# Causal attention of a decoder stage: 32-row score matmuls, decay through an identity product, probabilities normalized before their transposes, output made transposed in four column groups

## The chip, the cores and the metric

The kernel runs on one core of one Trainium2 chip. The metric is the device time of one execution in microseconds (us): 1625.27 us as the median of three runs (1624.49 to 1626.12).

## The reference, cut to what matters

The program is a decoder of two layers on x, 16 sequences of 128 tokens and 256 features. Each of six stages normalizes x, computes a branch and adds it to x. The change concerns the fourth: causal self-attention with a decay that is linear in distance.

```python
def _L1_attn_ref(x, q_w, q_b, k_w, k_b, v_w, v_b, o_w, o_b):
    # B, T, D = 16, 128, 256;  H, HD = 16, 16
    Q, K, V = proj_split(q_w, q_b), proj_split(k_w, k_b), proj_split(v_w, v_b)   # (B*H, T, HD)
    S = jnp.einsum('hid,hjd->hij', K, Q) * HD ** (-0.5)
    delta = idx[:, None] - idx[None, :]
    decay = jnp.where(delta < 0, 0.0, -delta.astype(jnp.float32))
    S = jnp.where(delta < 0, -jnp.inf, S) + decay
    C = jax.nn.softmax(S, axis=-1)
    attn = jnp.einsum('hij,hjd->hid', C, V)
    return attn.transpose(...).reshape(B, T, D) @ o_w.T + o_b
x = x + _L1_attn_ref(_layernorm(x, axis=-1), ...)
```

All of it is in float32. K plays the part of the query: rows of the scores are indexed by K, columns by Q.

## The kernel before, in words

The program is a sequence of stages, each in a block of its own with one instruction queue for each engine (TensorE, VectorE, ScalarE, GpSimd, and SyncE for transfers). Queues are in order and hand work over by counting semaphores; a new stage starts when all queues of the last one have ended. The order of the work in each queue is written out by hand. The residual `x` stays in SBUF, and `hT` holds the normalized tokens transposed, which one stage leaves for the next.

`stage4` treats one sequence (a block of 128 tokens) per step. The helper `pipeline(eng, 3, body)` runs `body(i, on)` for i from 0 to 18: steps 0 to 3 and 16 to 18 are written out, steps 4 to 15 are a hardware loop. Within a step, `on[d]` marks the work that is done for block i - d. The 16 heads of 16 features are handled in four quads q of four heads. For a block:

- ScalarE copies the block of `hT` to `hTs` (L1390). TensorE projects queries and keys (`project_qk`, L1564: eight matmuls) and values (`project_v`, L1571: two). ScalarE adds biases (`add_bias`, L1406: four activations).
- GpSimd makes `qm`, the query copy of each head with all rows of other heads set to zero (L1445, two products of 128x1024). So a score matmul uses all 128 rows: `scores`, L1578, one matmul of 512 columns per quad, into two PSUM banks that alternate.
- VectorE adds the decay and the causal mask out of PSUM into `sm` (`decayed`, L1463), reduces the maxima (L1469) and multiplies them by minus the scale (L1475). ScalarE takes 16 exponentials (`exps`, L1397) with scale and bias.
- TensorE transposes the unnormalized probabilities, a quad at a time, into one bank (`transpose_p`, L1585). VectorE copies each quad to `probT` (`copy_pT`, L1480). TensorE weighs `vx`, the values with a column of ones for each head (`weigh`, L1595: 16 matmuls of 17 columns).
- VectorE inverts the sums (L1499) and divides (L1504). TensorE transposes the two halves of the output (L1602), ScalarE copies them (L1412), TensorE projects (`project_y`, L1609: two matmuls), VectorE adds to `x` (L1485).
- The norm for the next stage follows: VectorE statistics (L228, L234, L239), a power on GpSimd (L250), VectorE applies it (L258), two transposes (L264, L265), ScalarE stores into `hT` (L270).

On this engine a float32 matmul is recorded as two MATMUL records with a weight load each; a transpose, and a matmul on F32R operands, as one.

Of the kernel before, what the change touches and what calls it, by code (L numbers as in the profile page):

```python
# [16 lines left out]
F32R = mybir.dt.float32r  # L17
# [32 lines left out]
def build_decoder(nc, A, out, stages=6):  # L50
    with ExitStack() as top:
# [54 lines left out]
        def clear_semaphores(pool, stage):  # L106
            for used in stage_sems[stage]:
# [43 lines left out]
        wo4 = c4(KD * D, "p (k n) -> p k n", k=KD)  # L151
        qk4_bias = c4(4)
# [3 lines left out]
        head_rows = c4(P // HD)  # L156
        loads4 = [(wqk4, A["wqk4"].rearrange("(k p) n -> p k n", p=P)), (wv4, A["wv4"].rearrange("(k p) n -> p k n", p=P)),
                  (wo4, A["wo4"].rearrange("(k p) n -> p k n", p=P)), (qk4_bias, A["qk4_bias"]), (v4_bias, A["v4_bias"]),
                  (o4_bias, A["o4_bias"]), (decay4, A["decay4"]), (head_rows, A["head_rows"])]
# [912 lines left out]
        def stage3(c, blocks):  # L1072
# [11 lines left out]
            spare_at = even_at + 4 * 2720  # L1084
# [266 lines left out]
        def stage4(c, blocks):  # L1351

            sem = sem_maker(4, c)
            s = NormSems(sem)
            w = carver(work)
            HT = P // HD
            VW = HD + 1
            qb = w(KD * P, "p (j t) -> p j t", j=KD)
            kT = w(KD * P, "p (j t) -> p j t", j=KD)
            qm = w(H * P, "p (h t) -> p h t", h=H)  # L1360
            vx = w(H * VW, "p (h e) -> p h e", h=H)
            sm = w(H * P, "p (h t) -> p h t", h=H)
            prob = w(H * P, "p (h t) -> p h t", h=H)
            probT = w(H * P, "p (h t) -> p h t", h=H)
            ao = w(D)
            aoT = w(D, "p (j t) -> p j t", j=KD)
            mx = w(H)
            nmx = w(H)
            rz = w(H)
            b_qk, b_v, b_S, b_pT, b_small, b_pv, b_y = bank[0], bank[1], (2, 3), 4, bank[5], bank[6], bank[7]  # L1370
            copied, qk_ps, qk_sb, q_mask, v_ps, v_sb = sem("hTs"), sem("qk"), sem("qk_sb"), sem("q_mask"), sem("v"), sem("v_sb")
            S_ps, S_decayed, S_max, S_neg, S_exp = sem("S"), sem("S_decayed"), sem("S_max"), sem("S_neg"), sem("S_exp")
            pT_ps, pT_sb, pv, z_inv, ao_sb = sem("pT"), sem("pT_sb"), sem("pv"), sem("z_inv"), sem("ao")
            aoT_ps, aoT_sb, y_ps = sem("aoT"), sem("aoT_sb"), sem("y")
            setup, x_bias = sem("setup"), sem("x_bias")
            quad = lambda q: slice(QUAD * q, QUAD * q + QUAD)
            block = blocks.enter_context(nc.Block())

# [5 lines left out]
            def _(act):  # L1384
                wait_weights(act, 4)

                def stage_h(n):
                    act.wait_ge(qk_ps, n)
                    act.wait_ge(v_ps, n)
                    nc.scalar.activation(hTs[:, :, :], hT[:, :, ds(n * P, P)], ACT.Copy).then_inc(copied, 1)  # L1390

                def exps(n, q):
                    wait_past(act, pT_ps, NQ * n + q - 3)
                    act.wait_ge(S_neg, NQ * n + q + 1)
                    for h in range(QUAD):
                        g = QUAD * q + h
                        a = nc.scalar.activation(prob[:, g, :], sm[:, g, :], ACT.Exp, bias=nmx[:, g:g + 1], scale=HD ** -0.5)  # L1397
                    a.then_inc(S_exp, 1)

                def add_bias(n):  # L1400
                    act.wait_ge(qk_ps, n + 1)
                    act.wait_ge(S_ps, NQ * n)
                    act.wait_ge(q_mask, 2 * n)
                    for j in range(2 * KD):
                        dst = qb[:, j, :] if j < KD else kT[:, j - KD, :]
                        a = nc.scalar.activation(dst, b_qk[:, j * P:j * P + P], ACT.Identity, bias=qk4_bias[:, j:j + 1])  # L1406
                    a.then_inc(qk_sb, 1)

                def copy_aoT(n):
                    act.wait_ge(aoT_ps, n + 1)  # L1410
                    act.wait_ge(y_ps, n)
                    nc.scalar.activation(aoT, b_small[:, 0:D].rearrange("p (j t) -> p j t", j=KD), ACT.Copy).then_inc(aoT_sb, 1)  # L1412

                def body(i, on):
                    if on[0]:
                        stage_h(i)
                    if on[0]:
                        add_bias(i)
                    if on[1]:
                        exps(i - 1, 3)  # L1420
                    if on[3]:
                        norm_store(act, s, i - 3, b_small)
                    if on[2]:
                        copy_aoT(i - 2)
                    if on[0]:
                        exps(i, 0)
                    if on[0]:
                        exps(i, 1)
                    if on[0]:
                        exps(i, 2)  # L1430
                pipeline(act, 3, body)

            @block.gpsimd
            def _(pool):
                clear_semaphores(pool, 3)
                wait_weights(pool, 4)

                def body(i, on):
                    if on[3]:
                        norm_rstd(pool, s, i - 3)  # L1440
                    if on[0]:
                        pool.wait_ge(qk_sb, i + 1)
                        pool.wait_ge(S_ps, NQ * i)
                        for j in range(KD):
                            nc.gpsimd.tensor_tensor(qm[:, j * HT:(j + 1) * HT, :], qb[:, j, :].unsqueeze(1).to_broadcast([P, HT, P]),  # L1445
                                                    head_rows.unsqueeze(2).to_broadcast([P, HT, P]), ALU.mult).then_inc(q_mask, 1)
                pipeline(pool, 3, body)
# [956 lines left out]
```

## Time and profile before

| | value |
|---|---|
| median of three runs | 1625.27 us (1624.49 to 1626.12) |
| the profiled execution's own time | 1619.2 us |
| its span in the profile | 1617.4 us |
| stage 4, from its first ScalarE copy to its last | 746.7 to 986.0 us |
| TensorE busy over the span | 1433.8 us |
| VectorE, ScalarE, GpSimd busy | 1027.2, 749.5, 617.7 us |
| mean granted TensorE clock | 0.952 |

PE is TensorE's matmuls, PEld its weight loads, which overlap them. DVE is VectorE, ACT ScalarE, POOL GpSimd, SP SyncE. The start of a record is measured and its duration includes the way through the array, so the pace of TensorE is read from start to start. In a timeline, neighbours of the same kind are merged into one row with a count. "PEclk" is the granted TensorE clock as a share of full speed.

### The profile page before, as it was taken

The page shows a single profiled execution, that of the slowest core. Times are in us where ns is not written, and L with a number is a line of the kernel's source. Part 1 is how long each engine was busy: PE and PEld are TensorE (multiplying, and loading weights), DVE is VectorE, ACT ScalarE, POOL GpSimd, SP SyncE. Part 2 cuts the span into 40 slices and gives each one's busy share as a digit, 9 for nine tenths or more (in the row PEclk, how much of TensorE's full clock was granted, in tenths as well). Part 3 has the DMA queues.
Part 4 walks back from the last instruction along what each step waited for, and adds up shares of the span by engine and source line. Part 5 has one row for each costly group of instructions (what it writes and reads, how often), then busy time and mean ns, then how long its engine had stood idle before and what let it go on. Part 6 is the DMA issues. An engine that isn't in the chain of part 4 may idle for free. (4 is left out here: it accounts for less than half of the span.)

```text
span 1617.4 us, 28968 instructions
## 1 busy us (share of the span) xinstructions
PE 1433.8 (89%) x8134; PEld 1144.0 (71%) x8134; DVE 1027.2 (64%) x3467; ACT 749.5 (46%) x2166; POOL 617.7 (38%) x608
## 2 busy tenths in 40 slices
PE   4887999999999997996999997399999999986693
PEld 2564777777777776785777775388888888775582
DVE  4796687887878776685777772145554555454254
ACT  3343566566665665563555543145455444411230
POOL 3342566666666662453333320022222221206353
PEclk9999999999999999998999997699999999978797
DMA  7002000000000001003000005500000000002455
GB/s 257 1 0 82 4 6 4 6 4 5 5 5 5 3 5 35 0 1 131 2 0 0 0 0 145 203 8 5 5 6 5 6 5 6 3 1 82 133 162 201
DMA packets 55817, 62.19 MB, mean 38 GB/s; under 512 B 4944, under 2 KB 51152, under 8 KB 55248
## 3 DMA queue, kind: packets, MB, share of 16 engines
q1 hardware_dynamic: 51920, 50.95, 9.6%
q0 software_dynamic: 3840, 10.56, 1.8%
q8 instruction: 27, 0.44, 0.1%
q14 instruction: 30, 0.25, 0.0%
HBM read 48.84 MB, written 19.04 MB: 42 GB/s over the span
## 5 line engine op out<-in xcount | busy, mean ns | idle before, releaser
L1882 POOL TENSOR_TENSOR work<-work 128x512 f32<-128x512 f32 x64 | 66.5, 1039 | 347.9 <-DVE work L1846 347.9
L1790 ACT ACTIVATE work<-work 128x128 f32<-128x128 f32 x256 | 99.6, 390 | 174.8 <-DVE work L1838 174.8
L911 DVE CUSTOM_DVE_ANT_0 work<-work 128x128 f32<-128x128 f32 x512 | 133.3, 315 | 58.7 <-ACT work L854 46.8
L1826 DVE TENSOR_TENSOR work<-bank,work 128x512 f32<-128x512 f32 x64 | 44.3, 692 | 151.3 <-PE bank L1733 151.3
L872 ACT ACTIVATE work<-bank,work 128x128 f32<-128x128 f32 x256 | 113.7, 454 | 53.9 <-DVE work L951 53.9
L1723 PE MATMUL bank<-hT,work 128*128 (+1 forms) x1024 | 126.1, 277 | 0.5 <-ACT work L1778 0.5
L1756 PE MATMUL bank<-work 128*128 128x256 f32 x512 | 122.3, 382 | 1.5 <-ACT work L1797 1.5
L820 PE MATMUL bank<-work 128*128 128x256 f32 x512 | 121.2, 380 | 0.7 <-ACT work L879 0.7
L1723 PEld LDWEIGHTS bank<-hT,work 128*128 128x128 f32 x1024 | 120.7, 194 | 0.7 <-ACT work L1778 0.7
L779 PE MATMUL bank<-ident,work 128*128 128x128 f32 x768 | 106.0, 274 | 10.2 <-POOL work L1053 6.5
L773 PE MATMUL bank<-wq_high_and_h 128*128 128x512 f32 x256 | 106.0, 495 | 0.0
L1733 PEld LDWEIGHTS bank<-work 128*128 128x128 f32 x512 | 62.8, 193 | 59.6 <-ACT work L1783 27.6
L779 PEld LDWEIGHTS bank<-ident,work 128*128 128x128 f32 x768 | 87.6, 141 | 22.9 <-issue 19.5
L1756 PEld LDWEIGHTS bank<-work 128*128 128x128 f32 x512 | 92.3, 190 | 13.3 <-ACT work L1797 3.1
L250 POOL TENSOR_TENSOR rstd<-var,neg_half 128x1 f32<-128x1 f32 x64 | 37.5, 586 | 166.6 <-DVE var L239 166.6
L1048 POOL TENSOR_TENSOR work<-work,neg_half 128x4 f32<-128x4 f32 x64 | 67.5, 1054 | 86.9 <-DVE work L923 86.9
L820 PEld LDWEIGHTS bank<-work 128*128 128x128 f32 x512 | 92.3, 190 | 11.5 <-ACT work L879 1.6
L1043 POOL TENSOR_TENSOR work<-work 128x512 f32<-128x512 f32 x64 | 66.6, 1040 | 83.6 <-DVE work L957 83.6
L1733 PE MATMUL bank<-work 128*128 128x128 f32 x512 | 72.9, 286 | 27.7 <-DMA work<-in_ctxT 26.1
L1397 ACT ACTIVATE work<-work 128x128 f32<-128x128 f32 x256 | 80.1, 394 | 32.3 <-DVE work L1475 31.7
L1058 POOL TENSOR_TENSOR work<-work,neg_half 128x4 f32<-128x4 f32 x64 | 73.8, 1154 | 19.9 <-DVE work L934 19.7
L865 ACT ACTIVATE work<-bank,arena_even 128x512 f32<-128x512 f32 x64 | 44.0, 687 | 68.2 <-PE bank L779 68.2
(281 smaller groups left out, 3581.5 us busy)
## 6 DMA issues: line engine op xcount, KB each, us to landing
h_rows<-in_pad_rows SPq DMA_DIRECT2D x1, 6240.0 KB, 24.6
work<-h_rows SPq DMA_DIRECT2D x12, 520.0 KB, 3.8
x_resid<-in_x SPq DMA_DIRECT2D x4, 512.0 KB, 5.6
arena_even<-in_L_xattn_Wq SPq DMA_DIRECT2D x1, 2048.0 KB, 11.6
arena_even<-in_L_xattn_Wo SPq DMA_DIRECT2D x1, 2048.0 KB, 19.6
work<-in_ctxT SPq DMA_DIRECT2D x32, 64.0 KB, 1.8
work<-in_ctx SPq DMA_DIRECT2D x32, 64.0 KB, 1.8
arena_odd<-in_L_ffn_w_gate_up SPq DMA_DIRECT2D x1, 2048.0 KB, 8.4
```

What stands on the lines that cost most here:

```text
L773: m = nc.tensor.matmul(bank[b_q][:, :], hp[:, part, k, :], wt[:, k, q * T4:(q + 1) * T4], start=(j == 0), stop=(j == len(terms) - 1))
L779: t = nc.tensor.transpose(bank[ps][:, h * P:h * P + P], src[:, h, :], ident[:, :])
L820: m = nc.tensor.matmul(b_y[:, 0:D], oT[:, q % 2, h, :], fold[:, QUAD * q + h, :], start=(q == 0 and h == 0), stop=(q == NQ - 1 and h == QU ...
L872: a = nc.scalar.activation(prob[:, q % 2, h, :], bank[b_S][:, h * P:h * P + P], ACT.Exp, bias=nmx[:, g:g + 1], scale=rq[:, g:g + 1], accum ...
L911: t = nc.vector.tensor_tensor_reduce(junk[:, h, :], v, v, 1.0, 0.0, ALU.mult, ALU.add, ssq[:, QUAD * q + h:QUAD * q + h + 1])
L1048: nc.gpsimd.tensor_tensor(rk[:, quad(q)], msq_k[:, quad(q)], neg_half[:, 0:QUAD], ALU.pow).then_inc(k_r, 1)
L1058: nc.gpsimd.tensor_tensor(rq[:, quad(q)], msq_q[:, quad(q)], neg_half[:, 0:QUAD], ALU.pow).then_inc(q_r, 1)
L1397: a = nc.scalar.activation(prob[:, g, :], sm[:, g, :], ACT.Exp, bias=nmx[:, g:g + 1], scale=HD ** -0.5)
L1723: m = nc.tensor.matmul(bank[b_proj][:, h * P:h * P + P], fold_qk[:, k, QUAD * q + h, :], hT[:, k, ds(n * P, P)], start=(k == 0), stop=(k = ...
L1733: m = nc.tensor.matmul(bank[b_S][:, h * P:h * P + P], qT[:, q % 2, h, :], ctxT, start=True, stop=True)
L1756: m = nc.tensor.matmul(b_y[:, 0:D], oT[:, q % 2, h, :], fold[:, QUAD * q + h, :], start=(q == 0 and h == 0), stop=(q == NQ - 1 and h == QU ...
L1790: a = nc.scalar.activation(prob[:, q % 2, h, :], prob[:, q % 2, h, :], ACT.Exp, bias=nmx[:, g:g + 1], scale=scale, accum_out=z[:, g:g + 1])
```

## The change

The attention of stage 4 is written anew.

- The decay and the causal mask, cast to F32R, come into PSUM through TensorE: an identity product of 512 columns opens each of four score banks. Four banks hold the scores of a block, where two alternated.
- Scores: for each quad of rows of 32 partitions and each half j, one matmul with 32 rows and 256 columns accumulates on top. The query copies come straight from ScalarE (`add_bias`: two activations for keys, four for queries with scale and bias that are zero for the other head). GpSimd's masking and the copy `hTs` are gone; projections read `hT`.
- The exponentials read PSUM. VectorE reduces the maxima with `negate`, and reduces sums of the probabilities; `invert` makes reciprocals for half a block. GpSimd multiplies the probabilities by them (`scale_p`, four products of 128x512), before the transposes.
- Copies of transposes: quads 0 and 2 on VectorE, 1 and 3 on ScalarE.
- Weighing: the values (16 features padded with zeros to 32) are the weights, and the transposed probabilities are streamed (128 columns). Each of four heads writes 32 partitions of one bank, so the output comes transposed; one ScalarE copy of 128x512 follows. The output weight is padded with zero rows to four chunks, and `project_y` has four matmuls.
- The values' projection and the output share a bank, and so do the query and key projections and the norm transposes. All 20 steps are written out; the hardware loop is gone. The decay constant is scaled to the scores after their scale.

The diff, cut to its core:

```diff
-            b_qk, b_v, b_S, b_pT, b_small, b_pv, b_y = bank[0], bank[1], (2, 3), 4, bank[5], bank[6], bank[7]
+            RG = 32
+            plan_r = nc.alloc_sbuf_tensor_at("decay_parts", [P, P + T4], F32R, offset=work_at)
+            ident_r, decay_r = plan_r[:, 0:P], plan_r[:, P:P + T4]
+            b_qk, b_v, b_S, b_pT, b_oT = bank[0], bank[1], bank[2:6], 6, bank[7]
+            b_h, b_y = b_qk[:, 0:D], b_v[:, D:2 * D]
+            def bodies(body):
+                for i in range(NB + 4):
+                    body(i, [0 <= i - d < NB for d in range(5)])
+            def pT_stored(eng, n, q):
+                wait_past(eng, pT_act if q % 2 else pT_dve, 2 * n + q // 2 + 1)
...
-                        a = nc.scalar.activation(prob[:, g, :], sm[:, g, :], ACT.Exp, bias=nmx[:, g:g + 1], scale=HD ** -0.5)
+                        a = nc.scalar.activation(prob[:, n % 2, g, :], b_S[q][:, h * P:h * P + P], ACT.Exp, bias=nmx[:, g:g + 1])
...
+                    for j in range(KD):
+                        nc.scalar.activation(kT[:, j, :], b_qk[:, (KD + j) * P:(KD + j + 1) * P], ACT.Identity, bias=k4_bias[:, j:j + 1])
+                        for side in range(2):
+                            a = nc.scalar.activation(qm[:, j, side, :], b_qk[:, j * P:j * P + P], ACT.Identity,
+                                                     bias=q_bias[:, 2 * j + side:2 * j + side + 1], scale=head_side[:, side:side + 1])
...
+                def body(i, on):
+                    if on[2]:
+                        copy_oT(i - 2)
+                    if on[3]:
+                        norm_store(act, s, i - 3, b_h)
+                    if on[0]:
+                        exps(i, 0)
+                        exps(i, 1)
+                    if on[1]:
+                        copy_pT(i - 1, 1)
+                    if on[0]:
+                        exps(i, 2)
+                        exps(i, 3)
+                    if i + 1 < NB:
+                        add_bias(i + 1)
+                    if on[1]:
+                        copy_pT(i - 1, 3)
...
+                def scale_p(n, q):
+                    pool.wait_ge(z_inv, 2 * n + q // 2 + 1)
+                    v = prob[:, n % 2, quad(q), :]
+                    nc.gpsimd.tensor_tensor(v, v, rz[:, quad(q)].unsqueeze(2).to_broadcast([P, QUAD, P]), ALU.mult).then_inc(scaled, 1)
...
+                    nc.vector.tensor_reduce(nmx[:, quad(q)], b_S[q][:, :].rearrange("p (h t) -> p h t", h=QUAD), AX_X, ALU.max,
+                                            negate=True).then_inc(S_neg, 1)
+                    nc.vector.tensor_reduce(z[:, quad(q)], prob[:, n % 2, quad(q), :], AX_X, ALU.add).then_inc(z_sum, 1)
...
+                def scores(n):
+                    pe.wait_ge(setup, 3)
+                    for q in range(NQ):
+                        wait_past(pe, S_exp, NQ * (n - 1) + q + 1)
+                        nc.tensor.matmul(b_S[q][:, :], ident_r, decay_r, start=True, stop=False)
+                    pe.wait_ge(qk_sb, n + 1)
+                    for j in range(KD):
+                        for q in range(NQ):
+                            rows = slice(q * RG, q * RG + RG)
+                            m = nc.tensor.matmul(b_S[q][:, 2 * j * P:2 * (j + 1) * P], kT[rows, j, :],
+                                                 qm[rows, j, :, :].rearrange("p s t -> p (s t)"), start=False, stop=(j == KD - 1))
...
+                        m = nc.tensor.matmul(b_oT[h * RG:h * RG + RG, q * P:q * P + P],
+                                             vx[:, n % 2, h // 2 * (H // 2) + 2 * q + h % 2, :], probT[:, QUAD * q + h, :], start=True, stop=True)
...
+                def body(i, on):
+                    if on[0]:
+                        scores(i)
+                    if on[2]:
+                        weigh(i - 2, 3)
+                    if on[3]:
+                        wait_past(pe, s.hT, i - 3)
+                        pe.wait_ge(qk_sb, min(i + 1, NB))
+                        norm_transpose(pe, s, i - 3, b_h)
+                    if on[1]:
+                        transpose_p(i - 1, 0)
+                    if on[0]:
+                        project_v(i)
+                    if on[1]:
+                        transpose_p(i - 1, 1)
+                        weigh(i - 1, 0)
+                    if i + 1 < NB:
+                        project_qk(i + 1)
+                    if on[1]:
+                        transpose_p(i - 1, 2)
+                        weigh(i - 1, 1)
+                    if on[2]:
+                        project_y(i - 2)
+                    if on[1]:
+                        transpose_p(i - 1, 3)
+                        weigh(i - 1, 2)
```

VectorE's step is: maxima of quad 0, copy of quad 0 (of the block before), maxima of quads 1 to 3, `copy_v`, sums and reciprocals of the first half, copy of quad 2, sums and reciprocals of the second half, then `add_y`, norm statistics and norm for block i - 2. GpSimd's is: two products, the norm's power for block i - 2, two products.

## Rows read from the trace of the kernel before

**Rows 1.** The page, busy time of each engine over the span.

```profile
PE 1433.8 (89%) x8134; PEld 1144.0 (71%) x8134; DVE 1027.2 (64%) x3467; ACT 749.5 (46%) x2166; POOL 617.7 (38%) x608
```

**Rows 2.** Windows: stretches of stage 4, busy time of each engine, clock.

```profile
core 0: us, PE busy (x) PEld busy (x) DVE busy (x) ACT busy (x) POOL busy (x), PEclk, DMA share, GB/s
...
864.00:960.00 96.00, 93.77 (x591) 72.77 (x590) 75.73 (x185) 49.65 (x161) 30.04 (x21) 1.00 0.00 0
...
973.00:986.30 13.30, 5.73 (x14) 2.85 (x13) 3.80 (x16) 1.15 (x3) 1.08 (x2) 0.50 0.01 1
```

**Rows 3.** Timeline of TensorE over one block: start, duration, engine, line, count.

```profile
883.93 1.95 PE L1564 MATMUL bank<-hTs,arena_even 128*128 128x128 f32 x16
885.72 0.60 PE L1585 MATMUL bank<-ident,work 128*128 128x128 f32 x4
...
889.41 1.12 PE L1578 MATMUL bank<-work 128*128 128x512 f32 x2
890.36 0.38 PE L1602 MATMUL bank<-ident,work 128*128 128x128 f32 x2
...
893.59 1.03 PE L1571 MATMUL bank<-arena_even,hTs 128*128 128x256 f32 x4
894.45 0.60 PE L1585 MATMUL bank<-ident,work 128*128 128x128 f32 x4
894.89 1.86 PE L1595 MATMUL bank<-work 128*128 128x17 f32 x16
896.60 1.11 PE L1609 MATMUL bank<-arena_even,work 128*128 128x256 f32 x4
897.54 1.95 PE L1564 MATMUL bank<-hTs,arena_even 128*128 128x128 f32 x16
```

**Rows 4.** Timelines of TensorE: first scores of blocks 0, 1, 3 and 15.

```profile
753.96 5.37 PE L1578 MATMUL bank<-work 128*128 128x512 f32 x8 [3.26 <-POOL work L1445]
...
767.72 2.66 PE L1578 MATMUL bank<-work 128*128 128x512 f32 x5
...
794.13 1.07 PE L1578 MATMUL bank<-work 128*128 128x512 f32 x2
...
957.45 1.12 PE L1578 MATMUL bank<-work 128*128 128x512 f32 x2
```

**Rows 5.** Timeline of the stage's end: last output projection, addition and store.

```profile
980.03 2.04 PE L1609 MATMUL bank<-arena_even,work 128*128 128x256 f32 x4 [0.56 <-ACT work L1412]
982.11 0.42 DVE L1485 TENSOR_TENSOR x_resid<-x_resid,bank 128x256 f32<-128x256 f32 x1 [4.68 <-PE bank L1609]
...
985.65 0.38 ACT L270 ACTIVATE hT<-bank 128x256 f32<-128x256 f32 x1 [5.76 <-PE bank L265]
```

**Rows 6.** Timeline of TensorE in stage 3: F32R matmuls of 512 columns.

```profile
688.73 2.01 PE L1309 MATMUL bank<-parts,w_ternary 128*128 128x512 f32 x8
690.57 1.13 PE L1321 MATMUL bank<-w_ternary,more_parts 128*128 128x256 f32 x8
```

**Rows 7.** The line of the probability transposes: duration in ns, least, median, greatest.

```profile
L1585 PE MATMUL bank<-ident,work x256: 272/273/301, 760.0 to 970.1; 128*128 128x128 f32 x128
```

**Rows 8.** Timelines: VectorE copy, ScalarE copy of 128x512, 12 exponentials, 4 biased copies.

```profile
743.85 0.60 ACT L1214 ACTIVATE hT<-bank 128x512 f32<-128x512 f32 x1 [4.16 <-PE bank L1299]
...
879.08 3.77 ACT L1397 ACTIVATE work<-work 128x128 f32<-128x128 f32 x12 [1.52 <-DVE work L1475]
...
881.84 0.68 DVE L1480 COPY work<-bank 128x512 f32<-128x512 f32 x1
...
886.08 1.14 ACT L1406 ACTIVATE work<-bank,arena_even 128x128 f32<-128x128 f32 x4 [2.93 <-PE bank L1564]
```

**Rows 9.** The page, groups of instructions: GpSimd, busy us and mean ns.

```profile
L1882 POOL TENSOR_TENSOR work<-work 128x512 f32<-128x512 f32 x64 | 66.5, 1039 | 347.9 <-DVE work L1846 347.9
...
L250 POOL TENSOR_TENSOR rstd<-var,neg_half 128x1 f32<-128x1 f32 x64 | 37.5, 586 | 166.6 <-DVE var L239 166.6
```

**Rows 10.** Timeline of the stage's start: the first projection.

```profile
747.34 3.36 PE L1564 MATMUL bank<-hTs,arena_even 128*128 128x128 f32 x16 [1.66 <-ACT hTs L1390]
```

More of the change, by code:

```diff
@@ L1524, in body @@
+                    if on[0]:
+                        for q in range(1, NQ):
+                            maxima(i, q)
+                        copy_v(i)
+                        sums(i, 0)
+                        sums(i, 1)
+                        invert(i, 0)
                     if on[1]:
                         copy_pT(i - 1, 2)
-                    if on[1]:
-                        copy_pT(i - 1, 3)
                     if on[0]:
-                        decayed(i, 0)
-                    if on[0]:
-                        maxima(i, 0)
@@ L1554, in _ @@
+                bodies(body)
             @block.tensor
@@ L1605, in project_y @@
-                def project_y(n):
-                    pe.wait_ge(s.x_new, n)
-                    pe.wait_ge(aoT_sb, n + 1)
-                    for j in range(KD):
-                        m = nc.tensor.matmul(b_y[:, 0:D], aoT[:, j, :], wo4[:, j, :], start=(j == 0), stop=(j == KD - 1))
+                        m = nc.tensor.matmul(b_oT[h * RG:h * RG + RG, q * P:q * P + P],
+                                             vx[:, n % 2, h // 2 * (H // 2) + 2 * q + h % 2, :], probT[:, QUAD * q + h, :], start=True, stop=True)
@@ L1610, in project_y @@
+                    m.then_inc(o_ps, 1)
+                def project_y(n):
+                    if n + 2 < NB:
+                        pe.wait_ge(v_sb, n + 3)
+                    wait_past(pe, s.x_new, n)
+                    pe.wait_ge(oT_sb, n + 1)
+                    for q in range(NQ):
+                        m = nc.tensor.matmul(b_y, oT[:, q, :], wo4[:, q, :], start=(q == 0), stop=(q == NQ - 1))
                     m.then_inc(y_ps, 1)
+                project_qk(0)
                 def body(i, on):
@@ L2361, in layout @@
     blocks = lambda v: np.ascontiguousarray(np.reshape(v, (2, P)).T)
+    side = t[:, None] // HD % 2 == np.arange(2)[None, :]
+    wo4 = np.zeros((NQ, QUAD, 32, D), np.float32)
+    for head, rows_of in enumerate(np.reshape(a["L1_attn_o_w"].T, (H, HD, D))):
+        wo4[head % 8 // 2, head // 8 * 2 + head % 2, 0:HD] = rows_of
     below = t[:, None] >= t[None, :]
```

270 lines of the change are left out of this document (89 added, 181 removed).

## The prediction

> **What bounds the kernel now.** I read the page first: TensorE is the busiest engine [rows 1], but a share over seven stages says nothing of the fourth, so I cut that stage into stretches. In its loop TensorE is busy 93.8 of 96 us at full clock, VectorE 75.7, ScalarE 49.7 and GpSimd 30.0; its last 13 us run at half clock with TensorE busy 5.7 us [rows 2]. Next the timeline of TensorE over one block [rows 3]. A float32 matmul shows as two records, here called passes, and starts follow each other without a hole. From one start to the next: query and key projections 1.79 us for 16 passes (0.112 each); four transposes 0.44; one score quad 0.95 for two 512-column passes; value projection 0.86 for four 256-column passes (0.215 each); eight weighings 1.71 for 16 passes (0.107); output projection 0.94 for four passes. A block is then 1.79 + 16 transposes 1.76 + 4 quads 3.80 + 0.86 + 16 weighings 3.42 + 0.94 + four small transposes 0.44 = 13.01 us. Blocks start their first scores 13.61 us apart ((957.45 - 794.13) / 12) [rows 4]. So TensorE is the bound, with 0.6 us of waits. Earlier bodies: 753.96 to 794.13, 40.2 us for three. After the last first-score start the stage needs 986.03 - 957.45 = 28.6 us [rows 4, 5].
>
> **Removed and added on TensorE, per block.** The four 512-column score matmuls (3.80), the 17-column weighings (3.42) and two output transposes (0.22) go. Unchanged: projections 1.79 and 0.86, probability transposes 1.76, norm transposes 0.22. The output projection doubles to four matmuls, 1.88. New are four identity products in F32R, 512 columns in one record: eight such took 1.84 us start to start, 0.23 each [rows 6], so 0.92 here. Unchanged work, the output projection and these make 7.43 us without scores and weighings.
>
> Scores become eight 32-row matmuls of 256 columns, 16 passes of 0.215; weighings become 16 matmuls with 32 output columns that stream 128 columns, 32 passes of about 0.112. No row of before has a matmul on part of the array, so whether they run beside each other must be bounded. Upper bound, nothing overlaps: 3.44 and 3.58 us. Lower bound, four at a time: 0.86 and 0.90. Passes start in program order in the rows, and the two passes of one matmul use the same part of the array. So I take the middle case: the second pass of a matmul runs beside the first pass of the next, 9 x 0.215 = 1.94 for the scores and 4 x 5 x 0.112 = 2.24 for the weighings. Sum 11.6 us.
>
> Between whole-array work and part-array work there are nine changes in a block: scores, weighing, norm transposes and first two probability transposes, weighing, projection, and so on round. What one costs no row shows. Zero is one bound; the other is the tail that a pass normally hides, 0.273 duration less 0.107 spacing = 0.166 [rows 3, 7]. I take 0.11, two thirds of it, because some changes fall where the engine waits anyway: 1.0 us a block.
>
> The Trainium skill ("TensorEngine Tiling (Array Packing)", Key Properties) says that a change of tiling mode drains the engine. By it the upper bound holds, 1.5 us, and the block is 0.5 us longer than I say. No row here can show it.
>
> **The other engines, walked from the first 32-row score at 0.** Scores end 1.94; weighing of the last quad two blocks back 2.05 to 2.6; norm transposes and first probability transposes to 3.5; value projection 4.3. VectorE's 0.69 copy of the first transposes [rows 8] lets the second four go at about 4.4, a wait of 0.1. Weighing, next projection, transposes, weighing, output projection (8.6 to 10.5), last transposes and weighing to 11.6, identity products to 12.6. ScalarE: copy of the output 0.60 (2.8 to 3.4), norm store to 3.9, eight exponentials at 3.77 / 12 = 0.314 to 6.4, copy 0.60 to 7.0, eight more to 9.6, six biased copies at 1.14 / 4 = 0.285 to 11.3 [rows 8]. The third transposes need the copy at 7.0 and TensorE reaches them at 7.3: hidden by 0.3. The next scores need the biased copies at 11.3, hidden by 1.3 beside the output projection. If the changes cost nothing, ScalarE's ring shows: the transposes wait until 7.1 and the block is about 11.9, not 11.7. VectorE: ten reductions and copies at 0.69 are 6.9; its small work is what 75.7 / 96 of 13.61 us leaves beside today's twelve such operations, 10.7 - 8.3 = 2.4 [rows 2]; 9.3 of 12.7. GpSimd: four products of 1.04 and a power of 0.59, 4.75 [rows 9]; the power for the norm stands ahead of the last two products, but these are needed 8 us later. The decay addition and the masking leave VectorE and GpSimd, where they were already covered; that gives nothing by itself. Period 11.6 + 1.0 + 0.1 = 12.7 us, against 13.61.
>
> **Ends of the stage.** The first projection no longer waits for the staging copy and starts 0.6 us earlier; at a partly lower clock it takes 3.36 us [rows 10], six biased copies 1.7, so the first scores stand at about 751.95 against 753.96: 2.0 us. Identity products lie beside the copies. Body 0 then needs the first scores, still at half clock (2.9), a maximum (0.7), 16 exponentials (5.0) and the biased copies (1.7), with hand-offs 10.8; body 1 at full clock 2.2 to its first maximum, then 5.0, a copy 0.6 and 1.7, 9.9 with hand-offs; body 2 is a block without norm transposes, 12.4. That is 33.1 against 40.2, 7.1 us gained. Tail: body 15 ends TensorE's part at 11.2, but the norm power holds GpSimd's last two products until 14.4, transposes and single-bank copies alternate to 19.9, the last weighing 20.7, the last output projection 22.1 to between 23.9 and 25.9 (before, four passes took 2.04 us at the low clock), and the norm chain 3.96 as now [rows 5]: about 29.0, 0.4 lost. Weight loads gain one small transfer and twice the bytes of the output weight during stage 3; the unrolled bodies need more instruction fetches. Both are costed at zero because TensorE's other work in these stretches covers them; uncovered, each would be a microsecond or two.
>
> **Sum:** 2.0 + 7.1 + 12 x (13.61 - 12.7) - 0.4 = 19.6 us. The profiled execution took 1619.2 (span 1617.4), 6.1 under the median; it becomes 1599.6, and the median 1625.3 - 19.6 = 1605.7.
>
> **Rivals.**
> (a) Part-array matmuls overlap four deep. Period 7.43 + 0.86 + 0.90 + 1.0 + 0.2 = 10.4; ScalarE's ring hardly holds it, since the weighing that its output copy waits for ends 1.4 earlier and the biased copies at 9.9. First three bodies 28.7 in place of 33.1. Gain 2.0 + 11.5 + 38.5 - 0.4 = 51.6: 1574. Against it: starts in order and two passes for each matmul. Chance 0.16.
> The Trainium skill ("TensorE: Matmul & The Clock Gate", Part 3) gives 3.07 times for four row tiles of single-pass data and says that matmuls start and end in order. By 3.07 scores and weighings would be 2.3 us, the period 10.8 and the time about 1579; no run here has shown it yet.
> (b) The other side: they do not overlap, because a pass waits until the array is free. Period 7.43 + 3.44 + 3.58 = 14.4 with free changes, 15.4 with mine. Twelve periods lose 10 to 22 us, the first bodies gain only about 1 to 3, the tail loses 1.5 more: 1631 to 1646, middle 1640. It turns at a period of 14.3, where 12 x 0.7 eats the 8.7 us of the ends. For it: no row shows any overlap of matmuls now. Chance 0.22.
> (c) The clock. TensorE was granted 0.50, 1.2 GHz, in the tail, busy 5.7 of 13.3 us [rows 2]. If the new block left such stretches, passes double there; one microsecond of work in each block slowed to two costs 12 to 15 us, and all of it over 100. Against: TensorE's queue has hardly a wait in the walk. Chance 0.05, 1620 upward.
> (d) ScalarE's ring is longer than walked, since exponentials now read PSUM and copies of transposes stand between them; at 0.45 instead of 0.314 each, 16 cost 2.2 more, add_bias ends at 13.5 and the period is 13.6: gain 8, 1617. Chance 0.09.
>
> **How the numbers follow.** My case, half overlap, has 0.48; its own range is 1596 (changes free, period 11.9) to 1613 (0.166 each, period 13.2). The range 1578 to 1643 takes in (b) and (d) and the lower edge of what lies between (a) and my case; about 0.2 stays out, mostly (a). About 0.2%, 3.3 us, is what a measurement can tell from nothing. Faster: 0.48 + 0.16 + 0.07 of (d) = 0.71; slower: 0.22 and most of (c) = 0.24, a little of it near zero; same 0.05.
>
> **What would show it.** Starts of the first 32-row scores 12.7 us apart; eight score matmuls in about 2 us and a weighing quad in about 0.56 (half overlap), against 3.4 and 0.9 (none) or 0.9 and 0.25 (full); a hole of about 0.1 at each change; identity products 0.9 a block; granted clock 1.0 in the loop; ScalarE waiting ahead of the output copy, not TensorE for the biased copies; decayed scores gone from VectorE. It is wrong if TensorE idles for ScalarE's copies, if the scores take over 3 us, or if the clock falls.

## The result, and the profile after

The changed kernel takes 1585.61 us (median of four runs, 1584.25 to 1587.03) against 1625.21: a ratio of 0.9756, interval 0.9739 to 0.9773, 39.6 us faster. The forecast was 1606 us within 1578 to 1643, faster by 19 us. The direction and the range held; the gain was twice the forecast. Rival (a), four matmuls deep, was given 0.16 and 1574 us. It is nearer (12 us off, against 20), but it too names only part of what happened.

The page of the changed kernel, its span, busy times and granted clock in 40 slices, answers to [rows 1]:

```profile
span 1582.5 us, 28834 instructions
PE 1395.1 (88%) x8358; PEld 1108.2 (70%) x8358; DVE 1005.0 (64%) x3374; ACT 767.7 (49%) x2214; POOL 625.2 (40%) x640
PEclk9999999999999999999899997799999999978796
```

TensorE works 39 us less in all, about as much as the kernel gained. In the loop it is still the fullest engine. This is its timeline over one block, which answers to [rows 3] (start, duration, engine, line, count):

```profile
852.12 1.20 PE L1559 MATMUL bank<-decay_parts 128*128 128x512 f32 x4
853.25 1.15 PE L1564 MATMUL bank<-work 32*128 32x256 f32 x16
854.32 0.43 PE L1582 MATMUL bank<-work 128*32 128x128 f32 x8
854.98 0.30 PE L265 MATMUL bank<-ident,h_sb 128*128 128x128 f32 x1 [0.23 <-DVE h_sb L259]
855.12 0.27 PE L266 MATMUL bank<-ident,h_sb 128*128 128x128 f32 x1
855.23 0.60 PE L1573 MATMUL bank<-ident,work 128*128 128x128 f32 x4
855.66 1.03 PE L1552 MATMUL bank<-arena_even,hT 128*128 128x256 f32 x4
856.77 0.63 PE L1573 MATMUL bank<-ident,work 128*128 128x128 f32 x4
857.33 0.43 PE L1582 MATMUL bank<-work 128*32 128x128 f32 x8
857.68 2.05 PE L1544 MATMUL bank<-hT,arena_even 128*128 128x128 f32 x16
859.57 0.60 PE L1573 MATMUL bank<-ident,work 128*128 128x128 f32 x4
860.10 0.43 PE L1582 MATMUL bank<-work 128*32 128x128 f32 x8
860.46 1.99 PE L1592 MATMUL bank<-arena_even,work 128*128 128x256 f32 x8
862.29 0.60 PE L1573 MATMUL bank<-ident,work 128*128 128x128 f32 x4
862.82 0.43 PE L1582 MATMUL bank<-work 128*32 128x128 f32 x8
863.18 1.20 PE L1559 MATMUL bank<-decay_parts 128*128 128x512 f32 x4
864.31 1.15 PE L1564 MATMUL bank<-work 32*128 32x256 f32 x16
```

The 16 score passes take 1.07 us from their start to that of the weighing behind them, where the four score quads took 3.8. A weighing quad takes 0.36, where its share was 0.86. Both include the change to or from whole-array work. In this block TensorE also waits twice: 0.30 us for the normalized tokens (854.32 to 854.98, where a weighing otherwise takes 0.36) and 0.24 us behind the value projection, which takes 1.11 to the next start where four such passes take 0.86; the transposes behind it need VectorE's copy of the first transposes. A narrow window on the same score group shows how:

```profile
852.92 0.40 PE L1559 MATMUL bank<-decay_parts 128*128 128x512 f32 x1
853.25 0.50 PE L1564 MATMUL bank<-work 32*128 32x256 f32 x4
```

Of 16 passes, four have started within 0.15 us, before 853.40, and their records, merged into one row, end at 853.75.

The first 32-row scores of blocks 0, 1, 2, 3 and 15 answer to [rows 4] (timelines of TensorE; block 0's wait is in brackets):

```profile
752.05 1.15 PE L1564 MATMUL bank<-work 32*128 32x256 f32 x16 [1.27 <-ACT work L1409]
760.21 2.09 PE L1564 MATMUL bank<-work 32*128 32x256 f32 x16 [1.41 <-ACT work L1409]
776.30 1.15 PE L1564 MATMUL bank<-work 32*128 32x256 f32 x16
786.87 1.15 PE L1564 MATMUL bank<-work 32*128 32x256 f32 x16
...
919.81 1.15 PE L1564 MATMUL bank<-work 32*128 32x256 f32 x16
```

So the period is (919.81 - 786.87) / 12 = 11.08 us, against 13.61, and the step from block 1 to block 2 takes 16.1 us. The last store of the stage ends at 949.56 + 0.38 = 949.94:

```profile
949.56 0.38 ACT L271 ACTIVATE hT<-bank 128x256 f32<-128x256 f32 x1 [4.63 <-PE bank L266]
```

| stretch of stage 4 | before | after | gained | forecast |
|---|---|---|---|---|
| first transfer of the stage to first scores | 7.40 | 5.65 | 1.75 | 2.0 |
| first scores of block 0 to block 3 | 40.17 | 34.82 | 5.35 | 7.1 |
| block 3 to block 15 | 163.32 | 132.94 | 30.38 | 10.9 |
| block 15 to the last store | 28.58 | 30.13 | -1.55 | -0.4 |
| stage | 239.47 | 203.54 | 35.93 | 19.6 |

(The stage begins with SyncE's first transfer, at 746.56 and 746.40 us.) The two profiled executions differ by 1619.2 - 1584.25 = 35.0 us. The medians differ by 39.6, because the execution shown of before was 6.0 us under its median, that of after 1.4.

Body 1 ran at half clock in this execution: 0.50 was granted from 759.6 to 773.2, and its score passes take 2.09 us where those of other blocks take 1.15. The prediction had body 0 at half clock and body 1 at full.

Two things in VectorE's timeline of the changed kernel have no counterpart in the prediction. At the end of body 0:

```profile
759.12 6.69 DVE L1532 TENSOR_TENSOR x_resid<-x_resid,arena_even 128x1024 f32<-128x1024 f32 x4
765.73 0.68 DVE L1476 TENSOR_REDUCE work<-bank 128x4 f32<-128x512 f32 x1
```

The four additions of the output bias stand ahead of the maxima of block 1, whose scores started at 760.21. And in every block of the loop:

```profile
853.14 0.54 POOL L251 TENSOR_TENSOR rstd<-var,neg_half 128x1 f32<-128x1 f32 x1 [1.84 <-DVE var L240]
853.64 2.09 POOL L1452 TENSOR_TENSOR work<-work 128x512 f32<-128x512 f32 x2
853.72 1.12 DVE L259 TENSOR_SCALAR h_sb<-x_resid,mv,rstd 128x256 f32<-128x256 f32 x1 [0.72 <-POOL rstd L251]
854.75 0.68 DVE L1476 TENSOR_REDUCE work<-bank 128x4 f32<-128x512 f32 x1
```

The normalization takes 1.12 us, where the median of that line is 0.41; a product of GpSimd started 0.08 us ahead of it.

### The profile page after: what moved, and what is told of

It is laid out like the page before. It is cut to its first block and busy times, and to the rows that moved or that the text cites. A ratio compares the mean times of both kernels' runs of the same rounds, so it can differ in the third digit from the quotient of the medians.

```text
span 1582.5 us, 28834 instructions
## 1 busy us (share of the span) xinstructions
PE 1395.1 (88%) x8358; PEld 1108.2 (70%) x8358; DVE 1005.0 (64%) x3374; ACT 767.7 (49%) x2214; POOL 625.2 (40%) x640
## 5 line engine op out<-in xcount | busy, mean ns | idle before, releaser
L1857 POOL TENSOR_TENSOR work<-work 128x512 f32<-128x512 f32 x64 | 66.5, 1039 | 347.1 <-DVE work L1821 347.1
L1765 ACT ACTIVATE work<-work 128x128 f32<-128x128 f32 x256 | 99.6, 390 | 174.9 <-DVE work L1813 174.9
L873 ACT ACTIVATE work<-bank,work 128x128 f32<-128x128 f32 x256 | 113.7, 454 | 54.1 <-DVE work L952 54.1
L780 PE MATMUL bank<-ident,work 128*128 128x128 f32 x768 | 105.7, 273 | 10.6 <-POOL work L1054 7.1
L1452 POOL TENSOR_TENSOR work<-work 128x512 f32<-128x512 f32 x64 | 67.8, 1081 | 91.8 <-DVE work L1487 91.8
L1044 POOL TENSOR_TENSOR work<-work 128x512 f32<-128x512 f32 x64 | 66.6, 1040 | 83.6 <-DVE work L958 83.6
L1400 ACT ACTIVATE work<-bank,work 128x128 f32<-128x128 f32 x256 | 71.3, 398 | 14.0 <-DVE work L1476 13.9
```

Source lines behind the costliest of these rows:

```text
L780: t = nc.tensor.transpose(bank[ps][:, h * P:h * P + P], src[:, h, :], ident[:, :])
L873: a = nc.scalar.activation(prob[:, q % 2, h, :], bank[b_S][:, h * P:h * P + P], ACT.Exp, bias=nmx[:, g:g + 1], scale=rq[:, g:g + 1], accum ...
L1400: a = nc.scalar.activation(prob[:, n % 2, g, :], b_S[q][:, h * P:h * P + P], ACT.Exp, bias=nmx[:, g:g + 1])
L1452: nc.gpsimd.tensor_tensor(v, v, rz[:, quad(q)].unsqueeze(2).to_broadcast([P, QUAD, P]), ALU.mult).then_inc(scaled, 1)
L1765: a = nc.scalar.activation(prob[:, q % 2, h, :], prob[:, q % 2, h, :], ACT.Exp, bias=nmx[:, g:g + 1], scale=scale, accum_out=z[:, g:g + 1])
```

## The experiments

All edits are made to the changed kernel. Times are medians beside runs of the kernel before on the same chip, and "ratio" is to the latter. Differences in us to the changed kernel are to its 1585.61; the kernel before took 1622.6 to 1625.7 us on the chips used, so they can be off by 3. A period is read from the starts of the first scores of blocks 3 to 15. The changed kernel was run once more as a control and gave 1587.24 us, 0.9759 (0.9742 to 0.9776):

> The changed kernel itself once more, on the chip of the three others, so that they can be compared with it: the ratio to the kernel before should be 0.976, within 0.003.

### Is it the overlap?

First, all column groups in one (VectorE's set-up also clears the bank, since three quarters of it stay unwritten):

```diff
-                        m = nc.tensor.matmul(b_oT[h * RG:h * RG + RG, q * P:q * P + P],
+                        m = nc.tensor.matmul(b_oT[0:RG, q * P:q * P + P],
```

> The changed kernel with all four heads of a weighing quad written to output partitions 0 to 31 (each overwrites the one before; partitions 32 to 127 stay zero, so the attention output is left incomplete). Same number of matmuls and columns, one column group. Theory: the gain is in column groups that run together; without that a quad takes 8 x 0.107 = 0.86 us and more in place of 0.36 with the change of mode, four quads 2.0 to 2.6 us a block more, of which all but some tenths reach the period: 25 to 40 us slower than the changed kernel. Rival: the weighing is cheap because 32 columns of weights load fast, and would be so in one group too: under 5 us slower.

Measured: 1616.46 us, ratio 0.9937 (0.9916 to 0.9959), 31 us slower than the changed kernel (29 by the ratios), period 13.32 us. TensorE's timeline:

```profile
804.31 1.06 PE L1583 MATMUL bank<-work 128*32 128x128 f32 x8
805.30 0.33 PE L265 MATMUL bank<-ident,h_sb 128*128 128x128 f32 x1
```

A quad now takes 0.99 us in place of 0.36. The rival, that the weighing is cheap because 32 columns of weights load fast, is out.

Second, all row groups in one:

```diff
-                            rows = slice(q * RG, q * RG + RG)
+                            rows = slice(0, RG)
```

> The changed kernel with all score matmuls reading rows 0 to 31 (the scores of the other row groups are left out and replaced by those of the first). Same number of matmuls and columns, one row group. Theory: row groups run together now, and 16 passes of 0.215 then take 3.44 us in place of 0.86: 2.6 us a block, 35 to 42 us slower than the changed kernel, back at or above the kernel before together with nothing else undone. Rival: the score matmuls are off the path and ScalarE's ring has the end: under 15 us slower.

Measured: 1640.43 us, ratio 1.0096 (1.0058 to 1.0134): 55 us slower than the changed kernel, and slower than the kernel before. The loss is larger than expected. The score group is as expected:

```profile
803.24 3.72 PE L1564 MATMUL bank<-work 32*128 32x256 f32 x16
806.88 0.42 PE L1582 MATMUL bank<-work 128*32 128x128 f32 x8
```

3.64 us in place of 1.07, and blocks 3 to 7 are 13.35 us apart, as 2.57 us more on TensorE, less the waits that they fill, would have it. From block 3 to block 15 the kernel needs 172.9 us in place of 132.9: 27 of the 40 us are this period, the other 13 fall in blocks at a lower granted clock. The tail loses 5 us more. Windows of four successive blocks (length, busy times, granted clock, DMA share, GB/s):

```profile
829.90:843.30 13.40, 13.32 (x100) 10.09 (x99) 9.28 (x20) 8.12 (x26) 4.68 (x6) 1.00 0.00 1
843.30:859.50 16.20, 16.20 (x99) 12.06 (x98) 9.28 (x20) 8.36 (x26) 4.59 (x6) 0.79 0.00 1
859.50:874.20 14.70, 14.70 (x99) 11.33 (x98) 9.28 (x20) 8.23 (x26) 4.62 (x6) 0.88 0.01 2
874.20:890.50 16.30, 16.30 (x99) 12.14 (x98) 9.28 (x20) 8.33 (x26) 4.65 (x6) 0.79 0.01 2
```

Third, both:

> One row group for all score matmuls and one column group for all weighings (part of scores and output left out or overwritten, as in the two runs that do one of them). It is the case in which nothing overlaps on TensorE. If TensorE is the bound all the way the two losses add: 31 and 55 us give about 1670, period about 16.5 us. If they share a wait the sum is smaller, down to the recorded price of the case in which nothing overlaps, 1631 to 1646.

Measured: 1670.36 us, ratio 1.0297 (1.0266 to 1.0329). The losses add (31 + 55 against 85). Without overlap the change would have made the kernel 48 us slower. Its clock in the loop was about 0.9, and its fastest blocks were 15.9 us apart. The outputs of these three runs are incomplete; they price the overlap and are no kernels to use.

### Does the order of the matmuls matter?

```diff
-                    for j in range(KD):
-                        for q in range(NQ):
+                    for q in range(NQ):
+                        for j in range(KD):
```

> The changed kernel with the two loops of the score matmuls exchanged: both halves of a row group one after the other, then the next row group. Same work, same result. Theory A (matmuls of different row groups run together only if they are neighbours in the order, a matmul waits for the one ahead of it on its own rows, and those behind it wait too): the pairing falls to about two at a time, eight score matmuls take 2 to 2.6 us in place of 0.9, the block period grows by about 1 to 1.5 us and the time by 15 to 23 us. Theory B (the engine picks any matmul whose rows are free): 0.9 us as now, time within 2 us of 1585.6.

Measured: 1587.06 us, ratio 0.9758 (0.9721 to 0.9794), period 11.08 us: theory B. TensorE's timelines, the whole group and a window of its first 0.12 us:

```profile
842.38 1.17 PE L1564 MATMUL bank<-work 32*128 32x256 f32 x16
843.48 0.43 PE L1582 MATMUL bank<-work 128*32 128x128 f32 x8
...
842.38 0.52 PE L1564 MATMUL bank<-work 32*128 32x256 f32 x4
```

The group takes 1.10 us, 0.03 more than in the other order, and four passes have started before 842.50. In this order the first four passes of the program use the same rows, and passes on the same rows start about 0.22 us apart (16 in 3.64 us, above). So the four that started together were on different rows, and passes on free rows went ahead of a pass that had to wait. My recorded assumption, that a matmul's two passes hold up those behind them, is false; the changed kernel's own order (two passes on each row group, four started together) says the same.

### What does TensorE's own new work cost?

> The changed kernel without the four identity products of a block: decay and causal mask are left out, the 32-row matmuls open the banks. Theory: TensorE is still the bound of the loop, so the 0.92 us of products and the 0.2 us of change behind them are saved in nearly every block: period 9.9 to 10.2, time 13 to 17 us less than the changed kernel. Rival: ScalarE's ring (exponentials, copies, biased copies) is close behind; then less than half of it comes back, under 8 us.

```diff
-                        nc.tensor.matmul(b_S[q][:, :], ident_r, decay_r, start=True, stop=False)
```

(and `start=True, stop=True` on both 32-row matmuls of a bank.) Measured: 1587.8 us, ratio 0.9769 (0.9744 to 0.9794), period 11.08 us. Nothing came back, less than even the rival said, and ScalarE was not what filled it. TensorE's timeline names it:

```profile
854.69 1.15 PE L1563 MATMUL bank<-work 32*128 32x256 f32 x16
855.76 0.43 PE L1581 MATMUL bank<-work 128*32 128x128 f32 x8
...
857.54 0.30 PE L265 MATMUL bank<-ident,h_sb 128*128 128x128 f32 x1 [1.35 <-DVE h_sb L259]
```

The 1.1 us saved became a wait for the normalized tokens, 1.35 us as the row counts it. That made a new theory: the loop is closed by a ring through the norm. In the changed kernel the output projection ends where the last transposes begin (851.23), then addition (851.43), statistics, power (853.14), normalization (853.72 to 854.84), norm transposes (854.98), probability transposes, values, transposes, weighing, query and key projection, transposes, weighing, and the output projection of the next block until 862.29: 11.06 us. The identity products, the scores and a weighing run beside the norm's part of it. Any walk from one output projection to the next fills one period; that this one closes the loop is what the next runs test.

### The ring, and the collision in it

```diff
                     if on[2]:
                         norm_rstd(pool, s, i - 2)
+                    if on[2]:
+                        pool.wait_ge(s.h, i - 1)
                     if on[0]:
                         scale_p(i, 2)
                         scale_p(i, 3)
```

> The changed kernel with one wait more: GpSimd's last two products of a block wait until VectorE has normalized the block before it, so the two do not run at the same time. Theory: VectorE's normalization takes 1.12 us in the loop in place of 0.41 because a product of GpSimd starts just ahead of it, and TensorE waits for it and, a little later, for the copy behind it. Expected: normalization 0.41 us, its wait on TensorE gone, block period 10.5 to 10.8 in place of 11.08, time 4 to 8 us less than the changed kernel (1578 to 1582). Rival: TensorE is full anyway, or the later products come too late: within 2 us of 1585.6 or slower.

Measured: 1577.86 us, ratio 0.9732 (0.9708 to 0.9756), period 10.78 us. VectorE and GpSimd:

```profile
841.88 0.41 DVE L259 TENSOR_SCALAR h_sb<-x_resid,mv,rstd 128x256 f32<-128x256 f32 x1 [0.72 <-POOL rstd L251]
842.37 1.04 POOL L1452 TENSOR_TENSOR work<-work 128x512 f32<-128x512 f32 x1 [0.53 <-DVE h_sb L259]
```

The normalization is back at 0.41 us, and TensorE waits for it no more. The ratio's interval overlaps that of the changed kernel (7.7 us less by the times, 3.9 by the ratios); the period in the profiles (3.6 us over 12 blocks) carries the verdict. The wait of 0.24 us for VectorE's copy is still there.

> The identity products left out (no decay, no mask), with GpSimd's products held until the normalization is done. Theory: the changed kernel's loop is closed by a ring through the norm (output projection, addition, statistics, power, normalization, norm transposes, value projection, weighing, projection, output projection of the next block), 11.07 us with a normalization of 1.12 us; the identity products lie beside it, so leaving them out alone gave nothing. With the normalization at 0.41 the ring is 10.37 us, and TensorE's own work of 10.78 us was then the bound; without the products that falls to 9.7 and the ring is left: period 10.35 to 10.45, about 4 to 5 us less in the stage's loop than with the wait alone. Rival (no such ring, TensorE's sum is the bound): period 9.7, 13 us less.

Measured: 1576.6 us, ratio 0.9701 (0.9685 to 0.9717), period 10.37 us, inside the narrow range that the ring gave and far from the 9.7 of its rival. 11.08 - 0.71 = 10.37.

The other way to open the ring leaves the collision in place:

```diff
-                    if on[3]:
-                        wait_past(pe, s.hT, i - 3)
-                        pe.wait_ge(qk_sb, min(i + 1, NB))
-                        norm_transpose(pe, s, i - 3, b_h)
                     if on[1]:
                         transpose_p(i - 1, 0)
                     if on[0]:
                         project_v(i)
+                    if on[3]:
+                        wait_past(pe, s.hT, i - 3)
+                        pe.wait_ge(qk_sb, min(i + 1, NB))
+                        norm_transpose(pe, s, i - 3, b_h)
```

with `norm_store(i - 3)` behind `exps(i, 0)` on ScalarE.

> The changed kernel with the norm transposes moved on TensorE from before the first probability transposes to behind the value projection, and the norm's store on ScalarE from before to behind the first four exponentials. Nothing else. Theory (ring through the norm): the normalization of 1.12 us is then covered by transposes and value projection, TensorE's sum is the bound again: period 10.5 to 10.8 in place of 11.07, 3 to 7 us less than the changed kernel. Rival: the later store makes the next projection or ScalarE's exponentials wait: period 11.0 or more, no gain.

Measured: 1576.24 us, ratio 0.9698 (0.9683 to 0.9714), 11 us less than the control beside it; period 10.57 us. The normalization still takes 1.12 us, and TensorE's norm transposes follow the value projection without a wait. The loop gives 6.1 us of the 11. The tail took 27.8 us in place of the control's 32.0; but tails of kernels whose end is the same differ by as much (30.1 and 32.0 in two executions of the changed kernel), so its part is not shown.

### The bias additions

```diff
+                for g in range(NG):
+                    xg = x[:, QUAD * g:QUAD * g + QUAD, :]
+                    nc.vector.tensor_tensor(xg, xg, o4_bias.unsqueeze(1).to_broadcast([P, QUAD, D]), ALU.add).then_inc(x_bias, 1)
                 dve.wait_ge(setup, 4)
...
-                    if i == 0:
-                        for g in range(NG):
-                            xg = x[:, QUAD * g:QUAD * g + QUAD, :]
-                            nc.vector.tensor_tensor(xg, xg, o4_bias.unsqueeze(1).to_broadcast([P, QUAD, D]), ALU.add).then_inc(x_bias, 1)
```

> The changed kernel with the four additions of the output bias to x moved from the end of VectorE's body 0 to its set-up, where VectorE is idle for 5 us. Theory: in the changed kernel they stand in front of the maxima of block 1 (6.69 us from 759.12), so blocks 1 to 2 start their scores 16.1 us apart and this costs 5 to 6 us. Expected: additions of 1.14 to 1.2 us each, blocks 1 to 2 about 10.5 us apart, total 5 to 6 us less than the changed kernel (about 1580). Rival: body 1 is slow because TensorE is at half clock and waits for GpSimd's products; then the time stays within 1 us of 1585.6.

Measured: 1580.92 us, ratio 0.9731 (0.9689 to 0.9773). The profile is plainer than the ratio:

```profile
750.83 4.63 DVE L1507 TENSOR_TENSOR x_resid<-x_resid,arena_even 128x1024 f32<-128x1024 f32 x4
755.23 1.15 PE L1563 MATMUL bank<-work 32*128 32x256 f32 x16 [0.89 <-ACT work L1409]
...
784.31 1.15 PE L1563 MATMUL bank<-work 32*128 32x256 f32 x16
```

Blocks 0 to 3 take 29.1 us in place of 34.8. But the control's take 33.6, with a mean granted clock of 0.90 where the first execution had 0.80: how long the clock stays low in body 1 differs from one execution to the next. Over the pairs of profiles that differ in this edit the gain is 5.7 and 4.5 us (this run against the two of the changed kernel), 3.4 (with GpSimd's wait) and 4.4 (with all edits). So the direction is as expected and the 5.7 is its upper end. The additions take 4.63 us in VectorE's idle set-up and took 6.69 beside GpSimd's products.

### Put together

Bias additions early and GpSimd's wait:

> Both edits together: additions of the bias in VectorE's set-up, and the wait on GpSimd. They act in different places (body 1, and blocks 3 to 15), so their gains add: 5.7 us plus that of the wait, 10 to 13 us less than the changed kernel, 1573 to 1576. Rival: the wait gives nothing and the sum is about 1580.

Measured: 1575.12 us, ratio 0.9702 (0.9676 to 0.9728), inside the expected 1573 to 1576, but only 2.7 us under GpSimd's wait alone on the same chip, with intervals that overlap. All three edits:

> All three edits: bias additions in the set-up, GpSimd's wait, norm transposes later. The first saves 5.7 us once; the others both act on the norm's ring, so they do not add: TensorE's sum bounds, with the wait for VectorE's copy behind the value projection now filled by the norm transposes: period 10.5 to 10.6, time 11 to 14 us less than the changed kernel. Rival: 10.78 as with the wait alone, 10 us less.

Measured: 1571.0 us, ratio 0.9667 (0.965 to 0.9684), period 10.57 us, the fastest of all, 16 us less than the control on its chip and 55 less than the kernel before. TensorE's window over nine blocks shows no idle time (length, then PE, PEld, DVE, ACT, POOL, clock):

```profile
800.00:900.00 100.00, 100.00 (x925) 75.37 (x923) 81.10 (x192) 77.78 (x248) 43.73 (x48) 1.00 0.01 2
```

## Why the prediction was right in direction and wrong in size

**What bounds the kernel.** Right for the kernel before; for the changed one only in part. Its loop is closed by the ring through the norm, at 11.08 us, and TensorE's sum, 10.57, is the bound only once the two waits (0.30 and 0.24 us) are out.

**Fixed work, 7.43 us a block.** Right within 0.1. Identity products and their change take 1.13, the output projection 1.83 (forecast 1.88), the query and key projection 1.89 (1.79).

**Scores and weighings: the step that failed.** "So I take the middle case: the second pass of a matmul runs beside the first pass of the next" gave 1.94 + 2.24 = 4.18 us. Measured are 1.07 and 4 x 0.36 = 2.51 with the changes of mode inside; without them it is about 0.86 + 4 x 0.22 = 1.74, four passes at a time. (This is an estimate, and the runs bear it out: 16 score passes one after another are 3.44, and undoing the overlap cost 2.57, which leaves 0.87.) The reason, that passes start in program order and a matmul's second pass holds up those behind it, came from rows in which every matmul uses the whole array. Such rows cannot tell it. Undone, the row groups cost 2.57 us a block and the column groups 4 x 0.63. This term is 2.4 us a block, 29 us over 12 blocks, and more than the whole miss of 20; the waits, the changes and the ends took back 5, 5 and 3. That the time still lies inside the range is partly luck: this term alone was off by 29 us, more than the 28 from the forecast to the range's lower end, and the other errors ran against it.
The Trainium skill ("TensorE: Matmul & The Clock Gate", Part 3) gives 3.07 times for four row tiles of 512 columns; that they hold single-pass data, as the prediction puts it, does not stand there. Here 3.64 against 1.07 is 3.4, with the change of mode in both, and the weighing's 0.99 against 0.36 is 2.8. The section's sentence that matmuls start and end in order does not describe the score passes in either order. I gave the case of four-deep overlap, for which there was a measured factor, a chance of 0.16 on the strength of an argument, and should have given it more.

**Nine changes at 0.11 us: too small.** Scores 1.07 - 0.86, identity products 1.13 - 0.92, weighing 0.36 - 0.22 four times, last transposes before a weighing 0.53 - 0.44 three times: 1.25 us. The projections behind a weighing hide more: the query and key projection takes 0.10 over its 1.79, the output projection 1.83 where eight passes of 0.215 are 1.72. With these the nine changes come to about 1.45 us, 0.16 each; no run isolates one, so this is an estimate. With 7.43 and 1.74 it makes 10.6 us, and the loop without waits is 10.57. That is near the prediction's upper bound of 1.5 us, which it did not take.
The prediction set beside that bound the drain that the Trainium skill ("TensorEngine Tiling (Array Packing)", Key Properties) states for a change of tiling mode. The trace agrees with it.

**Waits, 0.1 us a block: too small by 0.4.** The loop without waits is 10.57 us (all three edits), and the period is 11.08: 0.51 us. The walk held that no other engine sets the loop. At the period it assumed, 12.7, the norm's ring (11.06) was hidden. In rival (a), at 10.4, I looked only at ScalarE's ring and said that it hardly holds; the ring through the norm was not walked. Of the ring's length 0.71 us is the collision of GpSimd's product with VectorE's normalization. The prediction had the power "ahead of the last two products" in view, and only as a delay of the products.

**Ends.** The start was 1.75 against 2.0. Blocks 0 to 3 gained 5.35 against 7.1: faster matmuls gained more there, and the bias additions took 3.4 to 5.7 back, more where body 1 ran at half clock for longer. The prediction did not price them at all, though the diff moves them from the set-up into VectorE's body 0. The tail lost 1.55 against 0.4. The microsecond or two that the text names for uncovered weight loads and instruction fetches stands in no run.

**The other rivals.** (b), no overlap, is measured by the run with one group each: 1670 us, not 1640. Its fastest blocks are 15.9 us apart against the 15.4 of the text; the lower clock (17.1 us a block on average), costlier first blocks (42.3 us where 40.2 were needed before) and a tail of 35.5 us make the rest. (d), long exponentials, is out: eight take 2.20 us, 0.275 each, less than the 0.314 taken, as ScalarE's timeline of the changed kernel has it:

```profile
858.81 2.20 ACT L1400 ACTIVATE work<-bank,work 128x128 f32<-128x128 f32 x8
```

(c), the clock, did not happen in the changed kernel's loop, granted 1.00 from block 3 to block 15. It did in body 1 (0.50 from 759.6 to 773.2 us), which the prediction had at full clock, and in the runs that undo the row groups.

## What to carry to other kernels

Where several matmuls use different row or column groups of the array, price them from the factor at which they overlap, and bound that factor by a run, not by how whole-array matmuls behave; here each change between whole-array and part-array work cost about 0.16 us (an estimate). When a bound is lifted far, walk every ring again at the new period, the slow ones through statistics and norms included. Account for each instruction that a diff moves, also one that it moves "only" to the end of the first iteration, and see what runs on GpSimd at the moment when VectorE reads and writes SBUF.

## What the runs showed of the hardware

- Passes of 32-row matmuls on different row groups ran four deep in both orders tried: 1.07 us in one order, 1.10 in the other, 3.64 in one row group.
- VectorE's normalization (128x256, SBUF to SBUF) took 1.12 us when a 128x512 product of GpSimd had started 0.08 us before, 0.41 when that product was held back; additions of 128x1024 took 6.69 us beside GpSimd's products and 4.63 alone. Maxima out of PSUM and sums out of SBUF stayed at 0.68 beside them. The Trainium skill ("SBUF — State Buffer", SBUF: two separate sides) says that GpSimd's instructions and those of VectorE in a two-port mode or with two SBUF inputs take a shared pair of ports as an exclusive lock, for the whole instruction. That both were slower beside GpSimd fits it. The lengths fit only in part: a wait for all of a 1.04 us product and then 0.41 would have been about 1.37 us, and 1.12 was measured.
- With all scores in one row group, TensorE's clock was granted at 0.79 to 0.88 (means of stretches at 1.2 and at 2.4 GHz) in blocks in which it was busy without a break, after five blocks of the same content at 1.00. Each block held 3.6 us of 32-row matmuls one after another. With the column groups undone instead, 100 us of the loop ran at 1.00, and so did 100 us with all three edits, in which TensorE was busy without a break too. The runs do not tell what separates them, and why the first blocks were spared; that stays open.
